# A tile's stores and loads halved and issued step by step in a spectral and Sobel kernel

**Trace summary.** The page is one execution under the profiler, slowest core; times in us unless marked ns, Lnnn a source line. Parts: engine busy times, 40 slices in busy tenths (PEclk is TensorE's granted clock), DMA queues, the critical chain, the costliest instruction groups (busy, mean ns, idle before and its releaser), DMA issues.

```text
span 4489.8 us, 137162 instructions
## 1 busy us (share of the span) xinstructions
PE 4066.2 (91%) x48474; PEld 2543.9 (57%) x48474; DVE 3791.3 (84%) x5963; ACT 3136.3 (70%) x4490; POOL 551.6 (12%) x1025
## 2 busy tenths in 40 slices
PE   5898997459999999999999999999999999999984
PEld 2333333346666666666665666666666666666643
DVE  5999996559898989888898989898989898988874
ACT  1222223548888878887887888788878887888764
POOL 2000000011112111111111111111111112121000
PEclk8999999579999999999999999999999999999997
DMA  9999996076666656666766666666666666766664
GB/s 295 388 378 390 381 380 236 2 185 182 160 182 183 179 156 182 180 180 160 183 170 164 184 171 183 164 184 168 181 165 184 173 180 166 183 174 179 182 150 92
DMA packets 203118, 893.33 MB, mean 199 GB/s; under 512 B 53425, under 2 KB 53874, under 8 KB 130738
## 3 DMA queue, kind: packets, MB, share of 16 engines
q1 hardware_dynamic: 177202, 859.92, 65.3%
q0 software_dynamic: 25216, 24.37, 2.9%
HBM read 603.03 MB, written 281.09 MB: 197 GB/s over the span
## 4 chain that ended last, share of the span: by engine, by line
PE 73%; issue 4%; DMA 1%; ACT 1%; SPq 0%; DVE 0%; POOL 0%; ACTq 0%; POOLq 0%; DVEq 0%
PE gps L1004 53%; PE yps L945 16%; PE mps L923 3%; PE mps L945 1%; DMA out_dram<-xb 0%; DMA xb<-x_dram 0%; SPq L843 0%; PE mps L978 0%; ACT mag L1115 0%; DMA g_t<-strip_y 0%; ACT phi L1090 0%; ACT aside L1072 0%; ACT sq L1098 0%; SPq L786 0%; DVE xb L1159 0%
## 5 line engine op out<-in xcount | busy, mean ns | idle before, releaser
L1004 PE MATMUL gps<-phi,hmat 64*128 64x512 f32 (+1 forms) x10368 | 1621.5, 396 | 31.8 <-issue 19.8
L1004 PE MATMUL gps<-plo,hmat 64*128 64x512 f32 (+1 forms) x10368 | 1502.8, 371 | 19.3 <-issue 19.1
L1098 ACT ACTIVATE sq<-gps 128x1024 f32<-128x1024 f32 x1168 | 1199.5, 1027 | 448.5 <-PE gps L1004 447.6
L1004 PEld LDWEIGHTS gps<-phi,hmat 64*128 64x128 f32 x10368 | 861.6, 186 | 563.5 <-issue 471.0
L1004 PEld LDWEIGHTS gps<-plo,hmat 64*128 64x128 f32 x10368 | 955.8, 187 | 195.7 <-issue 24.1
L1176 DVE TENSOR_TENSOR ssum<-sq 128x512 f32<-128x512 f32 x1168 | 808.2, 692 | 240.6 <-ACT sq L1098 156.4
L1159 DVE TENSOR_TENSOR xb<-xb,yps 128x520 f32<-128x520 f32 x1152 | 797.3, 692 | 212.8 <-PE yps L945 212.2
L1108 ACT ACTIVATE mag<-ssum,eps_t,gscale 128x512 f32<-128x512 f32 x1152 | 941.0, 817 | 0.0
L1186 DVE SCALAR_TENSOR_TENSOR xb<-xb,mean,mag 128x516 f32<-128x516 f32 x1152 | 865.1, 751 | 3.3 <-issue 2.8
L945 PE MATMUL yps<-g_t,eh_t 64*32 64x260 f32 x18432 | 801.2, 394 | 57.6 <-issue 56.2
L1167 DVE TENSOR_TENSOR plo<-xb,phi 128x520 fp32r<-128x520 f32 x1168 | 811.1, 694 | 27.1 <-PE gps L1004 3.3
(11 more groups left out here) (106 smaller groups left out, 1373.8 us busy)
## 6 DMA issues: line engine op xcount, KB each, us to landing
xb<-x_dram SPq DMA_DIRECT2D x1152, 256.0 KB, 4.7
xa<-x_dram SPq DMA_DIRECT2D x128, 2048.0 KB, 14.1
out_dram<-xb SPq DMA_DIRECT2D x576, 448.0 KB
raw<-mixed_modes POOLq DMA_DIRECT2D x484, 32.0 KB, 4.2
mixed_modes<-split SPq DMA_DIRECT2D x8, 1024.0 KB
strip_y<-aside POOLq DMA_DIRECT2D x256, 16.2 KB, 3.6
g_t<-strip_y SPq DMA_DIRECT2D x4, 1040.0 KB, 7.2
wt<-w_dram POOLq DMA_DIRECT2D x32, 128.0 KB, 11.5
```

The lines of the kernel that those rows point to most:

```text
L1004: last = T.matmul(gps[s.two][:, d].rearrange("p (r v) -> p r v", r=RB)[:, blocks], hmat[rows, v, d, near], part[rows, s.three, blocks, u * ...
L1098: A.activation(sq[:, s.two], gps[s.two][:], ACT.Square).then_inc(sq_done, 1)
```

**Old kernel.**

| | before |
|---|---|
| time, median of 3 runs | 4504.35 us (4501.06 to 4558.49) |
| the profiled execution's own time | 4491.25 us |
| its span | 4489.8 us |
| TensorE matmuls busy | 4066.2 us (91%) |
| VectorE busy | 3791.3 us (84%) |
| ScalarE busy | 3136.3 us (70%) |
| bytes moved by DMA | 893.33 MB, mean 199 GB/s |
| granted TensorE clock, mean | 0.96 |

**Reference program.**

```python
def _L0_conv_ref(x, W):
    low = jnp.fft.rfft2(x, axes=(1, 2))[:, :32, :32, :]
    out_low = jnp.einsum('bxyc,xycd->bxyd', low, W)
    return jnp.fft.irfft2(pad(out_low), s=(h, w), axes=(1, 2))

def _L1_conv_ref(x):
    pooled = _avg_pool3_same(x)
    grad_x, grad_y = _depthwise3(pooled, kx), _depthwise3(pooled, ky)
    return jnp.sqrt(grad_x * grad_x + grad_y * grad_y + 1e-6)

x = x + _L0_conv_ref(_gn(x), L0_conv_W)      # _gn: group norm, 16 groups
x = x + _L1_conv_ref(_gn(x))
```

**Patch.** Each store of a tile's columns (both blocks of rows) is split in two, one per block, each with its own semaphore, and so is each load. Per step of the following tile one store is issued, on the count of steps that VectorE has finished (`out_done`). The load into the rows of the store issued two pieces earlier waits for that store's landing and, in addition, for a count of `x1_done`. The last two loads of a tile have no such count to wait for, and the last tile of the pass is not paced.

```diff
--- before.py
+++ after.py
@@ -683,7 +683,7 @@
         mps = ps("mps", [P, 2, 512], gr)
 
         x_in = [sem(f"x_in{i}") for i in range(XSLOTS)]
-        x_out = [sem(f"x_out{i}") for i in range(PH)]
+        x_out = [[sem(f"x_out{e}_{r}") for r in range(RB)] for e in range(PH)]
         cleared, ghost_ps, ghosts = sem("cleared"), sem("ghost_ps"), sem("ghosts")
         y_done, x1_done, hi_done, lo_done = sem("y_done"), sem("x1_done"), sem("hi_done"), sem("lo_done")
         half_done, grad_done, sq_done, sum_done = sem("half_done"), sem("grad_done"), sem("sq_done"), sem("sum_done")
@@ -771,17 +771,17 @@
                 return 16 * RB * PH * TURNS * (TILES // XSLOTS) + 16 * B * PH
             return 16 * RB * PH * (s.turn * (TILES // XSLOTS) + s.tile // XSLOTS + 1)
 
-        def stores(n, k):
-
-            return 16 * (n * (TILES + 1) + k + 2)
+        def stores(n, k, r):
+
+            return 16 * (n * TILES + k + 1 + (n + 1 if r == 0 else 0))
 
         with nc.Block() as block:
             @block.sync
             def _(sp):
 
-                def load(n, k, columns=range(PH)):
+                def load(n, k, columns=range(PH), blocks=range(RB)):
                     for e in columns:
-                        for r in range(RB):
+                        for r in blocks:
                             row = (RB * k + r) * VALID
                             sp.dma_start(xb[e * ROWS:(e + 1) * ROWS, k % XSLOTS, r, 1:1 + UP, :],
                                          x[n, row:row + ROWS, e, :].rearrange("h (u c) -> h u c", c=CH)
@@ -808,30 +808,36 @@
                         sp.dma_start(strip_ys[:, cg, r].rearrange("p g v -> p (g v)"),
                                      strip_y[cg * RB + r].rearrange("e b h g v -> (e b h) (g v)")).then_inc(strip_in, 16)
 
-                def store(n, k, e):
-                    slot, row = k % XSLOTS, RB * k * VALID + 2
+                def store(n, k, e, r):
+                    slot, row = k % XSLOTS, (RB * k + r) * VALID + 2
                     first = e * ROWS + 2
-                    dst = out[n, row:row + RB * VALID, e, :].rearrange("(r h) (u c) -> h r u c", r=RB, c=CH)
-                    if k == 0:
+                    if (k, r) == (0, 0):
                         sp.dma_start(out[n, 0:2, e, :].rearrange("h (u c) -> h u c", c=CH),
-                                     xb[e * ROWS:e * ROWS + 2, slot, 0, 1:1 + UP, :]).then_inc(x_out[e], 16)
-                    sp.dma_start(dst, xb[first:first + VALID, slot, :, 1:1 + UP, :]).then_inc(x_out[e], 16)
+                                     xb[e * ROWS:e * ROWS + 2, slot, 0, 1:1 + UP, :]).then_inc(x_out[e][r], 16)
+                    sp.dma_start(out[n, row:row + VALID, e, :].rearrange("h (u c) -> h u c", c=CH),
+                                 xb[first:first + VALID, slot, r, 1:1 + UP, :]).then_inc(x_out[e][r], 16)
 
                 def turn(n, last=False):
                     for k in range(TILES):
 
-                        sp.wait_ge(out_done, n * STEPS + (k + 1) * HG)
-                        alone(sp, passed)
                         after = k + XSLOTS
-                        for e in range(PH + 1):
-                            if e < PH:
-                                store(n, k, e)
-                            if e > 0:
-
-                                sp.wait_ge(x_out[e - 1], stores(n, k))
+                        paced = not (last and k == TILES - 1)
+                        for j in range(HG + 2):
+                            if j < HG:
+
+                                if j == 0 or paced:
+                                    sp.wait_ge(out_done, n * STEPS + (k + 1) * HG + j)
+                                    alone(sp, passed)
+                                store(n, k, j // RB, j % RB)
+                            if j > 1:
+                                e, r = (j - 2) // RB, (j - 2) % RB
+                                sp.wait_ge(x_out[e][r], stores(n, k, r))
                                 alone(sp, passed)
+                                if paced and j < HG:
+                                    sp.wait_ge(x1_done, n * STEPS + (k + 1) * HG + j + LAG_OUT + 1)
+                                    alone(sp, passed)
                                 if not (last and after >= TILES):
-                                    load(n + after // TILES, after % TILES, range(e - 1, e))
+                                    load(n + after // TILES, after % TILES, [e], [r])
                         if last and k in (0, TILES - 1):
                             load_strip_y(1 if k else 0)
                         if last and TILES <= after < TILES + CG:
@@ -854,9 +860,9 @@
                         for e in range(PH):
                             rows, r = of_strip(b, e, 2)
                             sp.dma_start(out[cg * B + b, STRIP0 + 2:, e, :].rearrange("h (u c) -> h u c", c=CH),
-                                         xb[rows, cg, r, 1:1 + UP, :]).then_inc(x_out[e], 16)
+                                         xb[rows, cg, r, 1:1 + UP, :]).then_inc(x_out[e][0], 16)
                 for e in range(PH):
-                    sp.wait_ge(x_out[e], stores(TURNS - 1, TILES - 1) + 16 * B * CG)
+                    sp.wait_ge(x_out[e][0], stores(TURNS - 1, TILES - 1, 0) + 16 * B * CG)
 
             @block.gpsimd
             def _(pool):
```

**Estimate beforehand.** TensorE was taken to bound the gradient pass. To 4504 us the prediction added 110 us of stalls for late loads and took off 45 us given back at loop edges: about 4570 us, range 4455 to 4700.

**After the run.** Slower: a run takes 4.1% more time than it did.

The kernel got slower: 4702.18 us (median of 4 runs, 4699.33 to 4710.62) against 4505.07 us before (median of 4 runs). The ratio is 1.0412, with a 95% interval of 1.0333 to 1.0491 (the quotient of the two medians is 1.044).

The account below looks back on a forecast made before the run.

Parts of the forecast that it names:

- a stall of 110 us: TensorE waiting 0.6 to 1.5 us for refills in nearly each of some 140 tiles: 85 to 210 us, centre 110.
- 45 us given back: At the loop's edges, thinner traffic was to shorten TensorE's waits without a semaphore; some 30 to 50 us might return.
- The lead: Time from issue of a tile's eighth store to TensorE's reading of the refilled tile's ghost columns: 6.0 us.
- The store's landing: Half of a 448 KB store, alone, was estimated to let its load go after 2.7 to 3.2 us.
- The load's landing: A load, 4.7 us from issue to landing by the median in bursts, was estimated at 3.2 to 4 us spread out.
- the chain: Store landing, then load landing, in series with issue, before the ghost columns: 6.6 to 7.5 us.
- The way to the other side: Lone half store and lone load each land in under 2.8 us, nothing stalls, loop edges return 45 us: 4460 us.

**Why the prediction was right in kind and short in size.**

I had forecast 4570 us with a range up to 4700 us, from a stall of 110 us less 45 us given back, and had held a change within 2% (0.52) likelier than one slower by over 2% (0.40). The kernel took 4702 us, 197 us more than before and 2 us above the top of the range. The mechanism is the one forecast; its size is not.

**What sets the time.** The main cause of the slower time is that the last load of a tile lands after TensorE needs it. TensorE reads two columns of each loaded tile (the ghost columns) two steps before the tile's own first step. Pacing spreads a tile's refill over eight steps, and TensorE then stands idle for 1.5 us ahead of the ghost columns in each of 141 tiles: 216.5 us of new waiting. With the same halved stores and loads but no pacing the kernel took 4447 us; with the pace ended one step earlier it took 4426 us, and two steps earlier 4444 us; as changed 4702 us; and one step later 5360 us (one run). Only a deadline gives this series.

**The lead, as predicted.** I had said that 6.0 us lie between the issue of a tile's eighth and last store and the ghost columns. In one tile of the trace after it is 2545.32 to 2551.3, the same; over the 141 tiles the median is 5.8 us.

**The store's landing, as predicted.** I had estimated 2.7 to 3.2 us for half a store. The last load follows its store by 2.9 us in that tile and by 3.1 us at the median. By the Trainium skill (DMA: Bandwidth & Descriptors, Anatomy of one DMA), a transfer issued from GpSimd costs a fixed 2.0 us or so plus its bytes at 436 GB/s. An estimate from that page for 224 KB is 2.5 us, a little below the 2.9 us seen here for a store issued from SyncE.

**The load's landing: the term that was too small.** I had estimated 3.2 to 4 us for a load that is spread out, and the median over all loads did become 3.4 us. The term that counts is the last load of a tile, though, and it is not spread out. The sixth load is held until VectorE has finished a further step (the count of `x1_done`), and the seventh and eighth follow as soon as their stores have landed, so three loads go within 1.8 us. The last one went at about 2548.2, and the ghost columns began at 2552.79, 4.6 us later (4.4 us at the median of 141 tiles). In the third of the tiles whose landings the trace tells one by one, each of the first five loads landed in 3.2 to 3.4 us at the median and the eighth in 4.6 us. With 2.9 us for the store, the chain is 7.5 us against a lead of 6.0 us, the very top of my 6.6 to 7.5 us. So the stall was 1.5 us a tile instead of the 0.8 us behind my centre: 216.5 us instead of 110 us. With the count taken out the kernel fell from 4702 to 4612 us and the waits in the tiles from 216.5 to 147.4 us, so the bunching that the count makes is about a third of this term.

**The sum itself.** The two landings alone added up to 5.9 to 7.2 us; I had allowed 0.7 us for issue at the lower end and 0.3 us at the upper. And the centre of 110 us lay below the middle of my own 85 to 210 us, for which I gave no reason. A stall from the top of that range, 210 us, less the 45 us given back would have made about 4670 us.

**What comes back: the size near, the reason only in part.** I expected 30 to 50 us back from waits without a semaphore at the edges of the loop over the image turns, through thinner traffic. From 1000 us on these waits fell by 67 us, from 97.9 to 31.2 us. About half of that needs no pacing: they were 72.7 us in the kernel before with only its stores issued in halves, and 62.4 us with halves unpaced (44.2 + 14.6 + 3.6). I had given halving by itself no gain, yet the kernel before with nothing but its stores in halves took 4441 us against 4499 us, and the halves without pacing 4447 us. Nor do all these waits lie at the loop's edges, as I had read them: in one round of the loop before, TensorE waited 6.8 us in three places at the edge (2442 to 2460 us) and 5.8 us in six places between edges (2070 to 2440 us). As changed it waited 4.2 us at an edge (2520 to 2545 us) and 0.2 us between (2090 to 2520 us), so most of what came back lay away from the edges. That any of them are instruction loads held up behind bulk traffic was argued only; no run here isolates it.

**What the sum left out.** Two terms were not in it. The waits at the strips, the last rows of the images at the end of the pass, grew by 24.9 us, from 30.5 to 55.4 us. They were 51 to 57 us in every kernel with the pace of the change or an earlier one, and 28.6 us with halves unpaced, so the pacing makes them. And TensorE was busy for 28 us more over the same matmuls. The mean granted clock of the span fell from 0.960 to 0.955; 4.5% of 4698.6 us less 4.0% of 4489.8 us is some 32 us, so the clock can account for it. With these, 216.5 + 24.9 - 66.7 + 28.4 = 203 us, against 208.8 us between the two profiled executions.

**The way to the other side.** I had given 4460 us if store and load landed in under 2.8 us each. They did not, but with one step more of lead the kernel ran in 4426 us. So the balance hung on 1.5 us in a tile of some 23 us.

**What to carry to other kernels.**

When a transfer is tied to step counts, add up the chain behind the last piece (store, landing, load, landing, with the pieces that leave beside it) and compare it with the time left until its first reader, not until its tile is due. The median time to landing says little: it fell here from 4.7 to 3.4 us while the kernel lost 4%. One step of slack was worth 276 us, and a second one nothing; so move the pace a step at a time and watch the waits of the one reader.

**What the runs showed of the hardware.**

- Issuing a 448 KB store of two blocks of 28 rows as two stores of 224 KB made the kernel 1.3% faster (4441.27 us, ratio 0.987), with the same bytes and the same DMA share of 0.67. SyncE's waits for stores to land fell from 930.6 to 589.0 us in 3000 us; why is open.
- Each added store brought 14 packets. The packets under 512 B rose from 53425 to 61489, which is 8064 for 576 more stores. The Trainium skill says (DMA: Bandwidth & Descriptors, Why a DMA increments its semaphore by 16 and not by 1) that a DMA is spread over the largest number of engines up to 16 that divides the slowest dimension of both its sides. For 28 rows that is 14, and the count of packets agrees, if each engine used adds one small packet; no run here varies the rows.
- With waits of 1.5 us a tile the granted clock from 1100 to 4100 us was 0.98 of full speed (0.99 before), and with waits of 4.6 us a tile 0.90. TensorE's busy time lay 28 us above that of the kernel before in the one case and 252 us (4318.4 - 4066.2) in the other.
- A tile's last load, one of three issued within 1.8 us, took 4.6 us to land, and each of the first five, issued one to a step, 3.2 to 3.4 us (medians).
